# Last batch: bias and final add of two tiles on GpSimd, their clips on VectorE

**Profiler page.** The page is one execution under the profiler, slowest core; times in us unless marked ns, Lnnn a source line. Parts: engine busy times, 40 slices in busy tenths (PEclk is TensorE's granted clock), DMA queues, the critical chain, the costliest instruction groups (busy, mean ns, idle before and its releaser), DMA issues.

```text
span 320.6 us, 5551 instructions
## 1 busy us (share of the span) xinstructions
PE 296.5 (92%) x1931; PEld 229.9 (72%) x1931; DVE 205.1 (64%) x356; ACT 130.7 (41%) x277; POOL 167.4 (52%) x142
## 2 busy tenths in 40 slices
PE   3697997969999999999999999999999999999991
PEld 2663633837777888888888888888888888888881
DVE  0433100567878767676767677767777777777796
ACT  4582312195255353535353535353535353535300
POOL 4000000564967474747474747575757575757540
PEclk9979999796999999999999999999999999999997
DMA  6999999710061625253535253435343434343033
GB/s 181 355 385 389 385 392 378 236 36 0 34 231 51 246 114 182 114 180 114 180 114 180 114 180 121 174 118 177 122 173 122 173 127 168 128 167 131 36 137 124
DMA packets 17919, 55.85 MB, mean 174 GB/s; under 512 B 2088, under 2 KB 10620, under 8 KB 13940
## 3 DMA queue, kind: packets, MB, share of 16 engines
q1 hardware_dynamic: 17440, 55.43, 48.1%
q10 hardware_dynamic: 468, 0.28, 0.5%
HBM read 38.89 MB, written 16.81 MB: 174 GB/s over the span
## 4 chain that ended last, share of the span: by engine, by line
PE 70%; DMA 14%; DVE 7%; SPq 3%; ACT 2%; issue 2%; POOL 1%; DVEq 0%; POOLq 0%; ACTq 0%
PE y_ps L799 16%; PE y_ps L801 15%; PE y_ps L800 15%; DMA dec<-in_L_cond_W_dec_dram 14%; PE xt_ps L747 7%; PE h_ps L764 4%; PE xt_ps L775 4%; PE r_ps L783 2%; PE h_ps L783 2%; SPq L203 2%; DVE y L472 1%; PE y_ps L875 1%; DVE xm_lo L448 1%; DVE y L579 1%; DVE x L459 1%
## 5 line engine op out<-in xcount | busy, mean ns | idle before, releaser
L658 POOL TENSOR_TENSOR x<-x,y 128x512 f32<-128x512 f32 x60 | 78.0, 1310 | 58.7 <-DVE y L478 58.7
L799 PE MATMUL y_ps<-w_hi,xm_hi 128*128 128x512 f32 x236 | 96.9, 411 | 1.9 <-DVE xm_lo L448 1.3
L801 PE MATMUL y_ps<-w_hi,xm_lo 128*128 128x512 f32 x236 | 94.0, 398 | 0.0
L800 PE MATMUL y_ps<-w_lo,xm_hi 128*128 128x512 f32 x236 | 93.6, 397 | 0.0
L651 POOL TENSOR_TENSOR y<-y,bias_all 128x512 f32<-128x512 f32 x60 | 76.7, 1289 | 20.6 <-DVE y L472 20.6
L303 ACT ACTIVATE xt<-xt_ps 128x512 f32<-128x512 f32 x64 | 33.5, 602 | 70.0 <-PE xt_ps L747 70.0
L799 PEld LDWEIGHTS y_ps<-w_hi,xm_hi 128*128 128x128 f32 x236 | 44.9, 190 | 15.2 <-issue 4.5
L478 DVE TENSOR_SCALAR y<-y 128x512 f32<-128x512 f32 x60 | 40.7, 698 | 18.7 <-POOL y L651 18.7
L801 PEld LDWEIGHTS y_ps<-w_hi,xm_lo 128*128 128x128 f32 x236 | 44.7, 189 | 10.7
L800 PEld LDWEIGHTS y_ps<-w_lo,xm_hi 128*128 128x128 f32 x236 | 45.0, 190 | 9.3
L323 ACT ACTIVATE xm_hi<-xt_ps,tab 128x512 fp32r<-128x512 f32 x60 | 36.6, 688 | 31.2 <-PE xt_ps L775 31.1
(11 more groups left out here) (128 smaller groups left out, 270.3 us busy)
## 6 DMA issues: line engine op xcount, KB each, us to landing
x_in<-in_x_dram SPq DMA_DIRECT2D x15, 1024.0 KB, 6.6
out_dram<-x SPq DMA_DIRECT2D x15, 1024.0 KB, 4.5
dec<-in_L_cond_W_dec_dram SPq DMA_DIRECT2D x14, 1020.0 KB, 14.3
d_all<-d_dram SPq DMA_DIRECT2D x16, 256.0 KB, 3.1
dec<-in_L_cond_W_dec_dram SPq DMA_DIRECT2D x2, 540.0 KB, 11.8
x_in<-in_L_cond_weight_dram SPq DMA_DIRECT2D x1, 1024.0 KB, 8.4
x<-in_x_dram SPq DMA_DIRECT2D x1, 1024.0 KB, 11.8
out_dram<-x SPq DMA_DIRECT2D x3, 256.0 KB, 2.5
```

What stands on the lines that cost most here:

```text
L658: eng.tensor_tensor(x1[half][:, t, :], x1[half][:, t, :], y[:, t, :], ALU.add).then_inc(out_ready, 1)
L799: eng.matmul(bank, xm_hi[half][:, c, toks], w_hi[:, c, :], start=c == 0, stop=False)
L800: eng.matmul(bank, xm_hi[half][:, c, toks], w_lo[:, c, :], start=False, stop=False)
L801: last = eng.matmul(bank, xm_lo[half][:, c, toks], w_hi[:, c, :], start=False, stop=c == CT - 1)
```

**Starting point.**

| | before |
|---|---|
| time, median of 3 runs | 321.22 us (320.94 to 323.93) |
| the profiled execution's own time | 322.78 us |
| span of its trace | 320.6 us |
| TensorE matmul busy | 296.5 us (92%) |
| VectorE busy | 205.1 us (64%) |
| GpSimd busy | 167.4 us (52%) |
| ScalarE busy | 130.7 us (41%) |
| last VectorE operation, final add of the last half tile | starts 317.82 us, 0.43 us |
| store of an output tile in the last batch, issue to landing | 2.5 us (median; 1.9 to 4.0) |

**Reference program.**

```python
def l0(x, mu, W_dec, b_dec, V):                 # K = 30
    U = (mu @ W_dec + b_dec).reshape(B, IN_DIM + 1, K)
    param = jnp.einsum('bik,kj->bij', U, V)
    weight, bias = param[:, :-1, :], param[:, -1, :]
    return jnp.einsum('bsd,bde->bse', x, weight) + bias[:, None, :]

def l1(x, w, weight, bias, affine_w, affine_b):
    styles = w @ (affine_w * gain).T + affine_b
    ws = weight[None, :, :] * styles[:, None, :]
    dcoefs = jax.lax.rsqrt(jnp.sum(ws * ws, axis=2) + 1e-08)
    y = jnp.einsum('blc,oc->blo', x * styles[:, None, :], weight)
    y = y * dcoefs[:, None, :]
    return jnp.clip(y + bias, -256.0, 256.0)

x = x + l0(x, cond, ...)
x = x + l1(x, cond, ...)
```

**Modification.** In the last batch GpSimd does the bias and the final add of tiles 0 and 1. VectorE multiplies and clips them, does all steps of tile 2, and the halves of tile 3 as before. The stores of tiles 0 and 1 wait for GpSimd's count of finished tiles (`out_ready`), and the counts of `last_step` are renumbered, since they now begin with tile 2.

```diff
 # SyncE, last batch
-                    for t in range(NT - 1):
-                        eng.wait_ge(last_step, TILE_STEPS * (t + 1))
+                    for t in range(NT - 2):
+                        eng.wait_ge(out_ready, NT * b + t + 1)
                         eng.dma_start(out_v[b][:, t, :], x1[half][:, t, :]).then_inc(out_stored[half], 16)
+                    eng.wait_ge(last_step, TILE_STEPS)
+                    eng.dma_start(out_v[b][:, NT - 2, :], x1[half][:, NT - 2, :]).then_inc(out_stored[half], 16)
                     for n, cols in enumerate(HALVES):
-                        eng.wait_ge(last_step, TILE_STEPS * (NT - 1) + HALF_STEPS * (n + 1))
+                        eng.wait_ge(last_step, TILE_STEPS + HALF_STEPS * (n + 1))
 # VectorE, last batch
-                end_whole_tile(half, 0)
-                for t in range(1, NT - 1):
-                    scale_y(turn, half, t, seen)
-                    end_whole_tile(half, t)
+                clip(turn, half, 0)
+                scale_y(turn, half, 1, seen)
+                clip(turn, half, 1)
+                scale_y(turn, half, 2, seen)
+                end_whole_tile(half, 2)
 # GpSimd
             def step(turn, half, seen, last=False):
-                if last:
-                    finish(turn + half - 1, 1 - half, 3)
-                    return
                 add_bias(turn, half, 0)
                 if seen >= 2:
                     finish(turn + half - 1, 1 - half, 3)
-                for t in range(NT - 1):
+                for t in range(NT - 1 if not last else 1):
                     finish(turn, half, t)
                     add_bias(turn, half, t + 1)
+                if last:
+                    finish(turn, half, 1)
```

More of the change, by code:

```diff
@@ L589, in end_whole_tile @@
                 eng.wait_ge(x1_made, NT * (B - 1) + t + 1)
-                end_tile(half, t, slice(0, C), TILE_STEPS * t)
+                end_tile(half, t, slice(0, C), 0)
             def step(turn, half, seen, last=False):
@@ L621, in step @@
                         .then_inc(last_step, 1)
-                    eng.wait_ge(last_step, TILE_STEPS * (NT - 1) + HALF_STEPS * n + 1)
-                    end_tile(half, NT - 1, cols, TILE_STEPS * (NT - 1) + HALF_STEPS * n + 1)
+                    eng.wait_ge(last_step, TILE_STEPS + HALF_STEPS * n + 1)
+                    end_tile(half, NT - 1, cols, TILE_STEPS + HALF_STEPS * n + 1)
             run_steps(eng, step)
```

**Effect.** The edit hardly moved the run time (+0.42%).

| | before | after |
|---|---|---|
| time, median of 21 runs each | 321.16 us (319.21 to 323.93) | 322.44 us (321.09 to 324.87) |
| the profiled execution's own time | 322.78 us | 322.66 us |
| span of its trace | 320.6 us | 320.7 us |
| VectorE busy | 205.1 us | 202.7 us |
| GpSimd busy | 167.4 us | 172.6 us |

The ratio is 1.0042, with a 95% interval of 1.0025 to 1.0060: a small loss, clear of noise in this comparison, above the forecast of 321.5 us and 0.14 us beyond the end of its range.

A forecast was written before the change was run, and what follows sets the result against it. VectorE bounds the last batch, its clip of tile 1 now waiting for GpSimd's queue: 0.26 us at the multiply of tile 2 plus 0.05 at a clip, so 321.22 + 0.3 is 321.5 us, 8 in 10 between 320.9 and 322.3.

The forecast's parts named there:

- VectorE, not TensorE, is what the end waits for: Last batch: TensorE's last matmul on tile 2 starts at 310.95 us, VectorE reaches that tile's multiply only at 312.49.
- GpSimd's queue eats the saving of four additions on VectorE: Last batch: tile 1's clip waits for GpSimd; some 2.8 us saved turn into waiting, tile 2's multiply starts 0.26 later.
- The change alters nothing behind the multiply of tile 2, apart from 0.05 us at the clip: Last batch: VectorE works without a stop from there, last stores included; GpSimd's final add touches tile 2's clip, 0.05 us.
- The strongest way to a slower kernel: Last batch: clips of tiles 1 and 2 both stretched from 0.43 to 1.40 beside GpSimd adds; end 2 us later, 323.5.

**Why the prediction was wrong.**

The forecast was 321.5 us, 0.3 more than the time before. Measured were 322.44 us against 321.16, ratio 1.0042 (1.0025 to 1.0060). The main cause of the loss that the traces show is a collision of two adds: GpSimd's final add of tile 1, which the change brings into the last batch, holds VectorE's bias add of tile 2, which takes 1.34 us instead of 0.69, on the path to the end. A second, smaller cause, 0.23 us, is the queue on GpSimd: its bias add of tile 1, for which VectorE's clip of tile 1 waits, stands behind two final adds. Together they are 0.88 us; whether the whole difference of 1.28 us between the medians is real stays open (below).

- **VectorE, not TensorE, is what the end waits for.** Right. With one GpSimd add of 1.29 us left out of the changed kernel's last batch, the last batch's work on VectorE became 1.24 us shorter.
- **GpSimd's queue eats the saving of four additions on VectorE.** Right, in mechanism and size. The four, some 2.8 us, became a wait of 3.04 us for GpSimd's bias add of tile 1. The multiply of tile 2 was forecast 0.26 us later and came 0.23 us later.
- **The change alters nothing behind the multiply of tile 2, apart from 0.05 us at the clip.** This step failed. My own schedule had GpSimd's final add of tile 1 run until it touched the clip of tile 2, so it lay beside the bias add of tile 2, which comes just before that clip; I put that at nothing and gave no reason. I looked for collisions only where the last batch before had shown one, at clips. The change puts a GpSimd add beside a VectorE add with both inputs in SBUF, begins it 0.49 us earlier, and VectorE is the one that loses: 0.65 us. The 0.05 us at the clip did not come, since GpSimd had ended (313.41) before the clip began (313.99). With the bias of tile 2 read from PSUM in place of SBUF and all else the same, apart from the copy that ScalarE made for it 11 us earlier, the add took 0.69 us again, beside the same GpSimd add, and the last batch was 0.65 us shorter. With one idle GpSimd add put into the kernel before, its bias add of tile 2 took 1.29 us and the last batch 0.61 us more.
- **What the profile before could have told.** In its steady batches VectorE's adds and multiplies of 128x512 take one input from PSUM, the matmul's result, and keep their 0.68 or 0.69 us beside GpSimd. VectorE operations with two inputs in SBUF met GpSimd adds in two places. One is in the setup, where a VectorE subtraction (`va_stat`) begins while GpSimd adds. Timelines of VectorE and GpSimd in the kernel before, taken narrow enough to show single operations:

```profile
69.14 0.97 DVE L535 TENSOR_TENSOR va_stat<-x,va_stat 32x512 fp32r<-32x512 f32 x1 [0.96 <-ACT va_stat L384]
68.29 1.28 POOL L651 TENSOR_TENSOR y<-y,bias_all 128x512 f32<-128x512 f32 x1
```

  It ends at 70.11, 0.54 us behind the end of GpSimd's add (69.57), as the held add of the changed last batch ends 0.55 us behind. What it takes unheld no trace shows. The other place is the last batch, where GpSimd's only operation began 0.23 us behind a VectorE bias add and took 1.60 us instead of 1.29:

```profile
307.44 1.60 POOL L658 TENSOR_TENSOR x<-x,y 128x512 f32<-128x512 f32 x1 [0.61 <-DVE y L478]
```

  A clip follows that bias add, but the clip is not needed for the stretch. In the changed kernel's setup the same subtraction is still under way when GpSimd's next add begins, and no clip is near:

```profile
67.91 1.15 DVE L538 TENSOR_TENSOR va_stat<-x,va_stat 32x512 fp32r<-32x512 f32 x1 [0.96 <-ACT va_stat L387]
68.48 1.71 POOL L655 TENSOR_TENSOR y<-y,bias_all 128x512 f32<-128x512 f32 x1
```

  Here GpSimd's add took 1.71 us and ended 1.13 us behind the subtraction (70.19 against 69.06); the one in the last batch of the kernel before ended 1.15 us behind the bias add (309.04 against 307.89).
- **By the page.** The Trainium skill, "SBUF — State Buffer", section "Who interferes with whom", says that a VectorE instruction with two SBUF inputs contends with a GpSimd instruction that reads SBUF, and that the one that starts first keeps the other out. The traces agree on both: 1.34 us with two SBUF inputs, 0.69 with one, and GpSimd stretched to 1.60 and 1.71 us where VectorE's operation began first.
- **The strongest way to a slower kernel.** The prediction named GpSimd adds beside VectorE as the danger, but at the two clips, and with 2 us. The clips of tiles 1 and 2 both kept 0.43 us; the add between them was hit.
- **The sum and the range.** With the missed 0.65 us the sum is 0.23 + 0.65 = 0.88 us, on 321.2 some 322.1, inside the range that I gave (320.9 to 322.3). The median came out 0.3 us above that. A second comparison of the same two kernels gave 0.64 us between the medians and a ratio of 1.0004 (0.9973 to 1.0035). The two differences between medians lie on either side of 0.88, and nothing in the last batch accounts for more. Whether the true difference is 0.88 or some tenths away stays open.

What makes the totals scatter can be read from the traces. Two executions, of the changed kernel and of the kernel before with the added GpSimd operation, agree to 0.03 us at 65.3 us, and differ by 2.59 us at the same operation further on (VectorE's `h_stack` at 90.11 and 87.52). Two things make up the 2.59.

The first 1.03 us comes at VectorE's clips in the setup. In the changed kernel GpSimd's add begins at 77.22 and the clip behind it at 77.33: the clip takes 1.46 us. In the other kernel the clip begins first, at 77.35 against 77.43 for GpSimd: it takes 0.41 us, and GpSimd's add 1.48. The next VectorE addition starts at 81.56 against 80.53.

The other 1.56 us comes with a fall of TensorE's clock. Windows of the changed kernel's trace show (columns: window, its length, busy us and count of PE, PEld, DVE, ACT, POOL, then granted clock, DMA share, GB/s):

```profile
70.00:74.00 4.00, 4.00 (x11) 2.83 (x12) 3.21 (x8) 3.46 (x6) 1.26 (x2) 0.59 0.00 0
...
82.00:86.00 4.00, 2.51 (x6) 2.05 (x7) 1.83 (x4) 0.00 (x0) 3.23 (x3) 0.69 0.31 131
86.00:90.00 4.00, 4.00 (x43) 2.98 (x43) 1.92 (x4) 0.28 (x1) 1.02 (x1) 0.88 0.62 174
```

and those of the other kernel:

```profile
82.00:86.00 4.00, 3.54 (x18) 2.64 (x22) 2.47 (x5) 0.00 (x0) 3.50 (x3) 1.00 0.23 98
86.00:90.00 4.00, 3.92 (x44) 2.89 (x45) 2.58 (x7) 2.18 (x6) 2.54 (x2) 1.00 0.97 348
```

Both fell to a granted clock of 0.5 to 0.6 after 70 us (0.59 and 0.57 in the window from 70 to 74); the first fell a second time, to 0.69 between 82 and 86 us, where the second stayed at 1.00. The same matmuls then took from 83.49 to 88.58 us, 5.09, against 3.53 (82.46 to 85.99). All this lies some 215 us ahead of the code that was changed. It moves a total by more than the change does, so only the stretch of the last batch could tell the theories apart.

**What to carry to other kernels.**

When work goes to GpSimd, list which VectorE operations will run beside it and where their inputs lie: adds and multiplies that read PSUM kept their time here, while adds with both inputs in SBUF and clips within SBUF did not when GpSimd's add had begun first. Look for such a pair in the whole profile, the setup included, and not only in the stage that is to be changed. Where the scatter of the total (over 2 us here) is larger than the effect, measure from one operation to another inside the changed stage: that distance repeated to 0.01 us in the two executions of the changed kernel.

**What the runs showed of the hardware that was not expected.**

- A VectorE add of 128x512 f32 with both inputs in SBUF is held by a GpSimd add that began before it: 0.69 us became 1.34, and it ended 0.55 us behind the end of GpSimd's (313.96 against 313.41). It was so in three kernels, with 1.34, 1.34 and 1.29 us, each time ending 0.55 us behind.
- The same add with its second input in PSUM ran beside the GpSimd add in 0.69 us, and GpSimd's kept its 1.28 us.
- The one that begins later is the one that is stretched. A VectorE clip took 1.46 us where GpSimd's add had begun 0.11 us ahead of it, and 0.41 where it began 0.08 us ahead of GpSimd's, which then took 1.48 instead of 1.28. A shift of 0.2 us in the start of one add decided between the two.
- In 4 us windows between 70 and 86 us TensorE's granted clock fell to as little as 0.50, the lower of its two levels (1.2 GHz against 2.4); values between are windows with some of each. In the window ahead of the first fall TensorE had been busy for 1.36 of 4 us (66 to 70 us of the changed kernel). The number and place of the falls differed from execution to execution, and with them the total.
